# A gated attention and mixture-of-experts block with every stage rebuilt: centred keys, raw transposes, routing in two groups, two-tile experts one ahead

**Trace summary.** The page is one execution under the profiler, slowest core; times in us unless marked ns, Lnnn a source line. Parts: engine busy times, 40 slices in busy tenths (PEclk is TensorE's granted clock), DMA queues, the critical chain, the costliest instruction groups (busy, mean ns, idle before and its releaser), DMA issues.

```text
span 213.9 us, 6513 instructions
## 1 busy us (share of the span) xinstructions
PE 184.5 (86%) x2004; PEld 159.4 (74%) x2004; DVE 144.9 (68%) x459; ACT 121.6 (57%) x325; POOL 114.9 (54%) x189
## 2 busy tenths in 40 slices
PE   6699989988897959979996999959999999997920
PEld 6555457857776659969986999949999998986910
DVE  3726536597994854985797995973995995955500
ACT  2353544573423004975995995964995995945600
POOL 1844233399986223556664656662655866565430
PEclk9755555896997996999999999996999999999996
DMA  6698300610114151878288685676486233332121
GB/s 154 151 348 291 104 0 8 188 50 6 49 54 147 49 170 29 253 220 234 41 238 238 182 235 133 162 191 171 142 225 160 49 54 54 52 52 31 29 29 22
DMA packets 23005, 26.71 MB, mean 125 GB/s; under 512 B 3786, under 2 KB 18194, under 8 KB 22962
## 3 DMA queue, kind: packets, MB, share of 16 engines
q1 hardware_dynamic: 15778, 18.41, 27.8%
q0 software_dynamic: 3888, 5.38, 14.6%
q10 hardware_dynamic: 3296, 2.38, 3.5%
HBM read 21.17 MB, written 4.98 MB: 122 GB/s over the span
## 4 chain that ended last, share of the span: by engine, by line
PE 67%; DVE 8%; POOL 7%; DMA 6%; issue 5%; ACT 3%; POOLq 1%; DVEq 0%; ACTq 0%
PE bank L1179 25%; PE bank L1192 21%; DMA ctx_sb<-xn_rows,gidx 5%; PE bank L986 4%; PE bank L1036 3%; POOL shared L590 3%; PE bank L1026 3%; POOL xn L542 2%; PE bank L1165 2%; PE bank L998 2%; PE bank L1015 2%; PE bank L1005 2%; DMA xs<-in_x 2%; PE bank L1089 2%; ACT whi L395 1%
## 5 line engine op out<-in xcount | busy, mean ns | idle before, releaser
L1179 PE MATMUL bank<-xhi,whi 128*128 128x128 f16 x320 | 56.8, 223 | 5.3 <-issue 3.5
L1179 PE MATMUL bank<-xlo,whi 128*128 128x128 f16 x320 | 56.7, 223 | 1.6 <-issue 1.6
L483 ACT ACTIVATE xn<-bank,b_sb 128x128 f32<-128x128 f32 x160 | 49.7, 365 | 14.5 <-PE bank L1179 12.2
L1179 PE MATMUL bank<-xhi,wlo 128*128 128x128 f16 x320 | 56.6, 223 | 0.0
L1192 PE MATMUL bank<-whi,xn 128*128 128x256 f16 x320 | 55.8, 273 | 0.0
L1192 PE MATMUL bank<-wlo,xn 128*128 128x256 f16 x160 | 43.6, 273 | 0.0
L942 DVE TENSOR_SCALAR xn<-xn 128x256 f16<-128x256 f32 x80 | 24.9, 312 | 25.4 <-ACT xn L483 25.3
L891 DVE SCALAR_TENSOR_TENSOR wlo<-stage,whi 128x512 f16<-128x512 f32 x64 | 40.0, 684 | 0.2 <-ACT whi L395 0.2
L653 POOL DMA_INDIRECT out_rows<-sim,sidx x20 | 33.3, 1664 | 8.6 <-POOL sidx L651 8.6
L1179 PEld LDWEIGHTS bank<-xhi,whi 128*128 128x128 f16 x320 | 32.1, 100 | 6.7 <-issue 6.4
L944 DVE SCALAR_TENSOR_TENSOR xn<-xn 128x256 f16<-128x256 f32 x80 | 34.2, 427 | 2.7
(11 more groups left out here) (134 smaller groups left out, 256.4 us busy)
## 6 DMA issues: line engine op xcount, KB each, us to landing
stage<-in_L_ffn_w SPq DMA_DIRECT2D x64, 256.0 KB, 4.3
xs<-in_x SPq DMA_DIRECT2D x4, 256.0 KB, 4.8
xn_rows<-xn ACTq DMA_DIRECT2D x4, 256.0 KB, 2.3
out_rows<-xs ACTq DMA_DIRECT2D x4, 256.0 KB, 2.9
ctx_sb<-xn_rows,gidx POOLq DMA_INDIRECT x21
out_rows<-sim,sidx POOLq DMA_INDIRECT x20
ctx_sb<-in_ctx ACTq DMA_DIRECT2D x1, 256.0 KB, 4.2
neggamma<-in_L_xattn_ln_gamma SPq DMA_DIRECT2D x1, 128.0 KB, 6.2
```

The source lines that it names most:

```text
L483: nc.scalar.activation(hact[:, f, :], bank[q][:, r * P:r * P + P], ACT.Gelu_apprx_tanh, bias=b1_sb[:, e * FC + f:e * FC + f + 1], scale=1. ...
L1179: m = pe.matmul(bank[q][:, r * P:r * P + P], wt[:, e, 0, w], xt[:, c, :], start=(k == 0), stop=(k == 3 * DC - 1))
```

**Timings so far.**

- time, median of 3 runs: 212.4 us (210.86 to 219.3)
- span of the profiled execution: 213.9 us
- PE busy: 184.5 us, 86%
- DVE busy: 144.9 us, 68%
- ACT busy: 121.6 us, 57%
- POOL busy: 114.9 us, 54%
- chain that ended last: PE 67%, DVE 8%, POOL 7%, DMA 6%, issue 5%
- moved by DMA: 26.71 MB, mean 125 GB/s

**Task.**

```python
# attention: p = layernorm(x)
kv = k_v @ W_k.T + b_k
out = einsum('bij,bjd->bid', p, kv)
sim = einsum('bid,bjd->bij', out, kv) * scale
sim = (sim - mean(sim)) * rsqrt(var(sim) + EPS) * ln_gamma + ln_beta
x = x + tanh(g_xattn) * softmax(sim)
# experts: y = layernorm(x)
gate_probs = softmax(y @ gate_w + gate_b)
weights, selected = top_k(gate_probs, 2)      # weights divided by their sum
h = gelu(einsum('nd,edf->enf', y, w1) + b1)
expert_out = einsum('enf,efd->end', h, w2) + b2
x = x + tanh(g_ffn) * einsum('ne,end->nd', comb, expert_out)   # comb: the weights, else 0
```

**Modification.**

- Attention: the mean over the keys is taken out of the context (a column of ones is added to it), so that a row of the similarities has no mean; the rows of x are transposed as they are, without the first layer norm, whose variance goes into the eps of the similarities' norm. Sums of squares come from ScalarE, and a second multiplier of VectorE reads the similarities from PSUM.
- Second layer norm: the logits are taken from raw rows with centred gate weights, and scaled afterwards; the normed rows that experts gather come from ScalarE.
- Routing: in two groups of four tiles of 128 tokens, where it was four batches; one table of ids, no table of weights. The combining weights are stored as 8 more columns of each gathered row.
- Second bias: once per token, by 8 matmuls behind the placing, added to x by VectorE.
- Experts: each takes two tiles at once (256 columns for w1) at fixed columns of the table, a third one if it has one, and any more in a loop behind all the others. The first products of an expert come before the second products of the expert ahead of it. Gathers and scatters always handle three tiles of each expert; unused slots point at padding rows. The weights are loaded in the order w1 of the next expert, then w2 of this one, and split in halves of 1024 columns in place of quarters of 512.

The core of the diff, with the pieces in the order of the file (`split_of(n)` counts the halves up to weight n; `third_second_products` is `second_products` with one tile):

```diff
+        ORDER = [0] + [n for e in range(1, E) for n in (2 * e, 2 * e - 1)] + [2 * E - 1]
...
+            def ctxT_copy(b):
+                act.wait_ge(cneg_ok, 1 + b // 2)
+                o = b % 2 * S
+                nc.scalar.activation(ctxT[:, b * S:b * S + S], bank[6 + b // 2][0:C + 1, o:o + S], ACT.Identity,
+                                     bias=cneg[:, b:b + 1], scale=1.0).then_inc(ctxT_ok, 1)
...
+            def squares(b):
                 for h in range(HB):
                     i = HB * b + h
+                    act.wait_ge(sim_mm, i + 1)
+                    nc.scalar.activation(xn[:, i, :], bank[4 + b % 2 * 2 + h][:, 0:S], ACT.Square,
+                                         accum_out=ssq[:, i:i + 1]).then_inc(sq_ok, 1)
...
+            def squares_of_rows(b):
+                act.wait_ge(mneg_ok, 1)
+                for i in range(HB * b, HB * b + HB):
+                    act.wait_ge(x2_ok, i + 1)
+                    nc.scalar.activation(xn[:, i, :], xs[:, i, :], ACT.Square, bias=mneg[:, 2, i:i + 1], scale=1.0,
+                                         accum_out=ssq2[:, i:i + 1]).then_inc(sq2_ok, 1)
+            def normed(b):
+                act.wait_ge(shift_ok, b + 1)
+                for i in range(HB * b, HB * b + HB):
+                    nc.scalar.activation(xn[:, i, :], xs[:, i, :], ACT.Identity, bias=shift[:, i:i + 1],
+                                         scale=rstd[:, 2, i:i + 1]).then_inc(xn2_ok, 1)
...
+            def second_columns(k):
+                act.wait_ge(slots_ok, k + 1)
+                for i in GROUPS[k]:
+                    if i == TT - 1:
+                        continue
+                    if i >= 2:
+                        act.wait_ge(second_col_ok, i - 1)
+                    nc.scalar.activation(coldist[:, i % 2, :], iota_r[:, 0:E * JT], ACT.Abs, bias=rcf[:, i, 1, 1:2],
+                                         scale=-1.0).then_inc(dist_ok, 1)
+                    act.wait_ge(dist_ok, i + 1)
+                    nc.scalar.activation(atcol[:, i * KTOP + 1, :], coldist[:, i % 2, :], ACT.Relu,
+                                         bias=idv[:, i:i + 1], scale=idn[:, i:i + 1]).then_inc(second_col_ok, 1)
...
+            def gather_pair(e):
+                if e >= 2:
+                    pool.wait_ge(xg_t, e - 1)
+                    pool.wait_ge(xlo_ok, e - 1)
+                for t in range(2):
+                    pool.indirect_dma_start(out=xg[e % 2][:, t, :], out_offset=None, in_=xn_rows,
+                                            in_offset=rows_of(e * JT + t)).then_inc(xg_in[e % 2], 16)
...
+            def scatter(e):
+                if e >= 1:
+                    pool.wait_ge(added, 32 * e)
+                    pool.wait_ge(added3, 16 * e)
+                for t in range(2):
+                    pool.wait_ge(y_ok, 2 * e + t + 1)
+                    pool.indirect_dma_start(out=out, out_offset=rows_of(e * JT + t), in_=ysb[:, t, :], in_offset=None,
+                                            compute_op=ALU.add).then_inc(added, 16)
...
+            def context_mean(i):
+                dve.wait_ge(ctx_t, i + 1)
+                link(v.tensor_reduce(cmean[:, 2 * i:2 * i + 2], bank[6 + i][0:C + 1, :].rearrange("p (b s) -> p b s", b=2),
+                                     mybir.AxisListType.X, ALU.add))
+                v.tensor_scalar(cneg[:, 2 * i:2 * i + 2], cmean[:, 2 * i:2 * i + 2], -1.0 / S, None,
+                                ALU.mult).then_inc(cneg_ok, 1)
...
+            def sim_variance(b):
+                t = slice(HB * b, HB * b + HB)
+                dve.wait_ge(sq_ok, HB * (b + 1))
+                v.scalar_tensor_tensor(out=veps[:, 1, t], in0=ssq[:, t], scalar=1.0 / S, in1=epsx[:, t],
+                                       op0=ALU.mult, op1=ALU.add).then_inc(veps2_ok, 1)
             def affine(b):
+                dve.wait_ge(rstd2_ok, b + 1)
                 for h in range(HB):
                     i = HB * b + h
+                    v.scalar_tensor_tensor(out=sim[:, b % 2, h, :], in0=bank[4 + b % 2 * 2 + h][:, 0:S],
+                                           scalar=rstd[:, 1, i:i + 1], in1=neggamma[:, :],
+                                           op0=ALU.mult, op1=ALU.mult).then_inc(gam_ok, 1)
+                for h in range(HB):
+                    i = HB * b + h
+                    dve.wait_ge(gam_ok, i + 1)
...
-            def residual_and_top_two(b, r):
...
+            def top_two(k):
+                t = slice(GROUPS[k][0], GROUPS[k][-1] + 1)
+                n = len(GROUPS[k])
+                last = B * (k + 1) // 2
+                dve.wait_ge(lg_mm, last)
+                dve.wait_ge(rstd3_ok, last)
+                link(v.tensor_tensor(lgs[:, t, :], bank[2 - k][:, 0:n * E].rearrange("p (h e) -> p h e", h=n),
+                                     rstd[:, 2, t].unsqueeze(2).broadcast_to([P, n, E]), ALU.mult))
+                link(v.tensor_tensor(lg[:, t, :], lgs[:, t, :], gb[:, :].unsqueeze(1).broadcast_to([P, n, E]), ALU.add))
+                found = mark(*[v.max(mx[:, i, :], lg[:, i, :]) for i in GROUPS[k]])
+                after(found)
+                v.tensor_tensor(dif[:, t], mx[:, t, 1], mx[:, t, 0], ALU.subtract).then_inc(dif_ok, 1)
+                after(mark(*[v.max_index(ix[:, i, :], mx[:, i, :], lg[:, i, :]) for i in GROUPS[k]]))
+                link(v.tensor_copy(ixf[:, t, :], ix[:, t, 0:KTOP]))
+                link(v.tensor_tensor(
+                    mask[:, t, :, :].rearrange("p h k e -> p (h k) e"),
+                    iota_e[:, :].unsqueeze(1).broadcast_to([P, n * KTOP, E]),
+                    ixf[:, t, :].rearrange("p h k -> p (h k)").unsqueeze(2).broadcast_to([P, n * KTOP, E]),
+                    ALU.is_equal))
+                v.tensor_tensor(mcount[:, t, :], mask[:, t, 0, :], mask[:, t, 1, :], ALU.add).then_inc(mask_ok, 1)
...
+            def place_ids(k):
+                for i in GROUPS[k]:
+                    for c in range(KTOP):
+                        v.tensor_scalar(atrow[:, i * KTOP + c, :], iota_r[:, :], rcf[:, i, c, 0:1], None,
+                                        ALU.is_equal).then_inc(atrow_ok, 1)
+                        if c == 0 or i == TT - 1:
+                            v.tensor_scalar(atcol[:, i * KTOP + c, :], iota_r[:, 0:E * JT], rcf[:, i, c, 1:2],
+                                            idv[:, i:i + 1], ALU.is_equal, ALU.mult).then_inc(atcol_ok, 1)
...
+            dve.wait_ge(gathers_sent, 1)
+            low_part(0, 0)
+            low_part(0, 1)
+            for b in range(B):
+                dve.wait_ge(bias_mm, b + 1)
+                v.tensor_tensor(xs[:, HB * b:HB * b + HB, :].rearrange("p a b -> p (a b)"),
+                                xs[:, HB * b:HB * b + HB, :].rearrange("p a b -> p (a b)"),
+                                bank[BIAS_BANK[b]][:, :], ALU.add).then_inc(bias_ok, 1)
+            low_part(1, 0)
+            dve.wait_ge(rows_out, 16 * B)
+            token_low(0)
+            low_part(1, 1)
+            low_part(2, 0)
...
+            def rows_transposed(b):
+                if b == 1:
+                    pe.wait_ge(x2T_second, 1)
+                else:
+                    pe.wait_ge(x2T_ok, max(b, 1))
             def logits(b):
                 if b == 0:
+                    transposed(B - 1)
                 else:
+                    rows_transposed(b - 1)
                 for h in range(HB):
+                    pe.wait_ge(x2_ok, HB * b + h + 1)
                     for c in range(DC):
+                        t = pe.transpose(bank[0][:, (h * DC + c) * P:(h * DC + c) * P + P],
+                                         xs[:, HB * b + h, c * P:c * P + P], ident[:, :])
+                t.then_inc(x2_t, 1)
+                if b == B - 1:
+                    ranks(0)
+                else:
+                    keep_warm(9)
                 if b == 0:
+                    pe.wait_ge(gwc_ok, 1)
+                    pe.wait_ge(b1_ok, 1)
+                if b == 2:
+                    pe.wait_ge(outT_ok, B)
+                rows_transposed(b)
+                for h in range(HB):
+                    i = HB * (b % 2) + h
+                    o = bank[2 - b // 2][:, i * E:i * E + E]
+                    for c in range(DC):
+                        m = pe.matmul(o, x2T[:, h, c, :], gwc[:, c, :], start=(c == 0), stop=(c == DC - 1))
+                m.then_inc(lg_mm, 1)
...
+            def place(k):
+                for i in GROUPS[k]:
+                    for c in range(KTOP):
+                        t = i * KTOP + c
+                        pe.wait_ge(atrow_ok, t + 1)
+                        if c == 0 or i == TT - 1:
+                            pe.wait_ge(atcol_ok, i + c + 1)
+                        else:
+                            pe.wait_ge(second_col_ok, i + 1)
+                        keep_warm(4)
+                        m = pe.matmul(bank[5][:, 0:E * JT], atrow[:, t, :], atcol[:, t, :],
```

(202 more changed lines are left out.)

1324 lines of the change are left out of this document (631 added, 693 removed).

**Estimate beforehand.** A serial chain of short steps was taken to bound the kernel up to 82 us, then TensorE to 204.8 us. Gains of 7 us in expert waits and 15 us ahead sum to 22, from 212.4 to about 190 us, range 181 to 202.

**Effect.** Change in run time: -12.2%.

| | before | after |
|---|---|---|
| time, median | 212.4 us | 185.0 us (183.57 to 188.89, 5 runs) |
| ratio after / before | | 0.878, 95% interval 0.869 to 0.887 |
| span of the profiled execution | 213.9 us | 187.1 us |
| last similarities end | 34.5 us | 26.2 us |
| first gather issued | 75.6 us | 49.4 us |

Some executions of every kernel are disturbed and take some per cent longer, among them those behind the traces of the kernel before, of the change (187.1 us against spans of 181.8 to 183.7 us of its four others) and of the runs cold, before_warm and no_lookahead, so stages read from these traces are good to some 3 us, and ratios leave such executions out.

What follows compares the result with a forecast made beforehand.

Steps and rivals of the forecast that it cites:

- the stretch ahead of the experts: Everything before the first expert product: forecast to start at about 67 us instead of 82.5, 15 us gained.
- the way from the last similarities to the first gather: Softmax, logits and routing ahead of the experts: 41 us before, forecast as 10 us plus 14 us.
- the last softmax and logits: After the last similarities, ahead of routing: the last batch's softmax and logits, estimated at 10 us.
- two routing passes: Ahead of the first gather: four passes become two on VectorE and ScalarE, about 7 us each, 14 us.
- one serial chain of short steps: Up to 82 us, ahead of the experts: short dependent steps on all engines were said to set the time.
- the term that was missing: Attention: the forecast named no gain up to the last similarities, which ended at 34.5 us before.
- Gather to first product: Between routing and experts: the same 4.62 us gather with 4 us around it.
- time goes by columns: TensorE in the experts: two tiles at once hardly shorten its work; 2.68 us and 2.62 us cited.
- the 12 us of waits: TensorE's expert waits for gathers and weight splits: other expert work fills them, 5 us left, 7 us gained.
- The other side: End of the experts: fourth tiles and VectorE routing saving nothing give about 222 us; slower by over 2%: chance 0.04.
- The way to 222 us: Two experts' fourth tiles in the unoverlapped end loop, some 14 us apiece, with routing on VectorE saving nothing.

Runs made afterwards that it cites:

- cold: The changed kernel with the filler matmuls of ones left out of its attention stage: 191.65 us, ratio to before 0.912.
- before_warm: The kernel before with filler matmuls of ones added in its attention stage: 206.48 us against 211.94, ratio 0.983.
- no_lookahead: The changed kernel with each expert finished before the next one's first products, still two tiles at once: 214.08 us.

**Why the prediction was right, and which terms it missed.**

**The outcome and its main cause.** The forecast was 190 us, with a range of 181 to 202; 185.0 us were measured, from 212.4. The main cause is that the stretch ahead of the experts became shorter: the first expert product starts at 59.1 us in place of 82.5, which is 23.4 of the 26.8 us that the two traces differ by: 17.9 us less from the last similarities to the first gather, 8.3 us less for attention ahead of it, and 2.8 us more from the gather to the first product. Undoing three of its parts one at a time cost part of the gain each time: with the filler matmuls of attention left out the kernel took 191.65 us (+6.7), with the row matrices of the placing on GpSimd 189.4 us (+4.4), with VectorE's routing in four passes in place of two 188.4 us (+3.4). These three are 14.5 us (13.4 if the fillers are counted at 5.6, by the three lower of their four runs). The rest of that stretch, the norm that left GpSimd, the attention steps that no longer stand between the routing passes, the bias that left the routing, was not isolated by a run. Against the forecast's sum, the stretch ahead of the experts came out 8 us better (59.1 us for 67.1) and the experts' 3 us worse in the same trace (3.9 us gained for 7), so a part of the closeness is that two misses offset each other.

**Routing: right in size, and in mechanism as far as it was tried.** The prediction gave 24 us to the way from the last similarities to the first gather (10 for the last softmax and logits, 14 for two routing passes), where it had been 41; it took 23.2 us. The reading behind it was that this stretch is one serial chain of short steps, so that every step taken out counts in full, and the two runs on the placing and on the passes bear it out: the table of ids came 4.4 and 4.1 us later, the first product 3.5 and 3.1 us later, and the time rose by 4.4 and 3.4 us. About 0.9 us of the first product's start is covered by the store of the combining weights, which lands at 48.4 us where the table stands at 47.5. The passes are the smaller part of it: two added passes cost 3.4 us together, where the forecast had 14 us for two, and 1.5 us of the table's delay with them is TensorE's placing at half clock, not steps of VectorE.

**Attention: the term that was missing.** The sum started from the last similarities at 34.5 us and took it that the change leaves them there. They ended at 26.2 us. The sign was on the page of the kernel before, whose row of granted clock, in 40 slices of 5.35 us, reads 5 in tenths from about 11 to 37 us: TensorE did attention at 1.2 GHz.

```profile
PEclk9755555896997996999999999996999999999996
```

The change put filler matmuls ahead of attention's first products and between its parts, the granted clock is 1.00 there, and a batch's similarities fell from 2.00 to 1.06 us. With the fillers alone taken out again the clock went to 0.50, the last similarities ended at 36.2 us, and the time was 191.65 us (190.6 without the highest of four runs): with the term at nothing, as the forecast had it, its 190 us are met. Fillers alone in the kernel before gave 206.5 us against 210.0, with a higher mean clock, but the only trace of that run does not show where. The Trainium skill has the rule: the page "TensorE: Matmul & The Clock Gate", section "What's actually happening", says that the reduced rate is the default and that activity lifts it. The trace agrees as to the fillers, by 0.50 without and 1.00 with them. As to activity in general it does not: without the fillers TensorE was busy for all of 10 us, twice in a row, with short fp32 matmuls and transposes, and the clock stayed at 0.50.

**Gather to first product: about as forecast, with a new wait in it.** Counted were 8.6 us (4.6 for the gather, 4 around it); it is 9.7 us, from 6.9 before. The first gathered rows are transposed by 54.7 us, but VectorE first finishes the split of the first weights, then adds the second bias (2.47 us) and splits half of the next weights (1.14 us), so the split tokens are there only at 58.8 us and TensorE idles for 3.2 us. In that trace its granted clock is then 0.79 from 59 to 73 us, and the first 24 products take 5.28 us where later ones take 2.62. This last loss is of the one execution traced: with the row matrices on GpSimd or the routing in four passes the same 24 products took 2.78 us.

**Experts: the reading of TensorE was right, the reason given for a gain is not the one that counts.** That time goes by columns, so that two tiles at once save nothing, holds: 48 matmuls of 128 columns took 2.68 us before, 48 of 256 take 5.24. By the Trainium skill, the page "TensorE: Matmul & The Clock Gate", section "Wait — 56ns, not 53.3ns?", matmuls of 128 columns start 55.6 ns apart at full clock; the trace agrees, with 2.68 us / 48 = 55.8 ns. The forecast was that being one expert ahead fills 7 of the 12 us of waits. The stage went from 122.1 to 118.2 us, 3.9 us shorter, in the trace of the change, and to 115.3 and 115.4 us, 6.8 us shorter, in the two traces just named, whose experts are the same; so the size is about right, as far as the one trace of the kernel before can tell. But the overlap is not needed for it: with each expert finished before the next one starts, the third tile split ahead of the weights and the scatters issued earlier, the kernel took 179.6 us, 5.4 us less than with the overlap, and its expert stage 112.0 us against 110.4 us of TensorE's work, so nearly all of the waits go without it. The same without that order took 214.1 us, with 18.6 us of waits for the third tile's split rows. So the order in which the engines serve the experts decides, and the overlap hides a poor order at the price of some waits and of a later last scatter (9.8 us from the last product to the end against 6.8). Which of the three edits of the better order gives how much was not tried.

**The other side.** The way to 222 us, experts with a fourth tile in the loop at the end, did not come up: four experts have a third tile and none more, by the 16 paired and 4 single tiles in the trace.

**What to carry to other kernels.**

Read the row of granted clock before costing a stage by its durations: here attention at half clock had a gain in it that the shorter chain did not bring, and 52 fillers cost less than they gave back. Look for the wait behind which the clock fell, since 16 fillers that ran after it did not lift it. In this serial chain of short steps a step counted nearly in full, on VectorE and on GpSimd, so count the steps and move them off the slowest engine. Before experts or tiles are overlapped, put the waiting work in the order in which it is needed; here the order without overlap, with the third tile's split and the scatters served first, beat the overlap by 5.4 us.

**What the runs showed of the hardware that was not expected.**

- Short matmuls of attention kept TensorE busy for 10.00 of 10 us and yet ran at a granted clock of 0.50; with 52 filler matmuls of ones ahead of them and between them it was 1.00, over the same stretch. Without them the clock fell at 8 us, behind 2 us in which TensorE was busy for 0.78 us (0.35 us in the kernel before), and came back only after 38 us.
- A wait of TensorE can cost twice: after four waits of 3.8 to 5.9 us the third tile's first products took 301 ns on average in place of 219, with a granted clock of 0.50 from 69 to 75 us behind the longest one.
- Making one 128x128 one-hot matrix in fp16 took 608 ns on GpSimd and 244 ns on VectorE.
